# Graph network on one core: attention rounds with the edges on the partitions

**Profile.** One profiled execution on the slowest core, in us unless ns is written; L12 is line 12 of the kernel. 1 busy time (PEld: TensorE's weight loads), 2 busy tenths in 40 slices (PEclk: granted clock), 3 DMA queues, 4 the chain that ended last, 5 costly groups with the idle time before them and its releaser, 6 DMA issues.

```text
span 8515.5 us, 126671 instructions
## 1 busy us (share of the span) xinstructions
PE 4538.1 (53%) x23315; PEld 2677.5 (31%) x23315; DVE 3805.2 (45%) x5438; ACT 2055.2 (24%) x4885; POOL 5693.2 (67%) x5874
## 2 busy tenths in 40 slices
PE   1333326666665666665633333666656666566664
PEld 0111113444443444444322222333323333233332
DVE  4444448999995999996133332111111111111112
ACT  0111114444442444443111111111111111111111
POOL 4777766666664666664277775777767777677776
PEclk9999997666665666666555555556555655556555
DMA  3566645556653565564233332555535555355544
GB/s 98 157 157 157 161 121 124 130 131 129 131 130 82 131 129 130 130 129 88 80 65 66 66 65 64 114 111 111 113 85 114 110 113 112 85 113 112 112 111 87
DMA packets 1950134, 948.64 MB, mean 111 GB/s; under 512 B 1302696, under 2 KB 1788018, under 8 KB 1950066
## 3 DMA queue, kind: packets, MB, share of 16 engines
q1 hardware_dynamic: 1442706, 674.48, 33.2%
q0 software_dynamic: 187392, 193.93, 12.0%
q10 hardware_dynamic: 319968, 79.47, 4.1%
HBM read 694.44 MB, written 252.51 MB: 111 GB/s over the span
## 4 chain that ended last, share of the span: by engine, by line
PE 23%; issue 19%; POOL 8%; DVE 1%; DMA 1%; ACT 1%; POOLq 0%; ACTq 0%; DVEq 0%
POOL rows L762 8%; PE ps L932 6%; PE ps L907 6%; PE ps L903 5%; PE ps L940 2%; PE ps L491 1%; PE ps L542 1%; PE ps L484 0%; DMA rows<-src_table,idx 0%; POOL agg L772 0%; DMA states_sum<-hb 0%; DMA agg<-states_sum,last_i 0%; DVE gx L564 0%; DVE agg L597 0%; DVE gs L565 0%
## 5 line engine op out<-in xcount | busy, mean ns | idle before, releaser
L762 POOL DMA_INDIRECT rows<-src_table,idx x5656 | 5491.8, 971 | 2532.9 <-issue 1637.9
L893 PE MATMUL ps<-ident,rows 128*64 128x128 f32 x3232 | 772.2, 387 | 1489.6 <-issue 737.5
L1022 DVE TENSOR_TENSOR_SCAN st<-pen,st,ps 128x512 f32<-128x512 f32 x300 | 383.9, 1280 | 2593.7 <-PE ps L932 2593.7
L903 PE MATMUL ps<-ident,rows 128*128 128x128 f32 x1212 | 564.4, 466 | 1163.1 <-issue 1021.1
L940 PEld LDWEIGHTS ps<-ident,st 64*128 64x128 f32 (+2 forms) x4444 | 743.2, 213 | 948.4 <-issue 918.2
L918 PE MATMUL ps<-sel,win 128*97 128x128 fp8e4 x4848 | 524.1, 285 | 865.6 <-issue 844.7
L893 PEld LDWEIGHTS ps<-ident,rows 128*64 128x64 f32 x3232 | 453.1, 155 | 1614.7 <-issue 1455.8
L940 PE MATMUL ps<-ident,st 64*128 64x64 f32 (+2 forms) x4444 | 880.6, 348 | 23.8 <-DVE st L1022 23.8
L1022 DVE TENSOR_TENSOR_SCAN st<-sel,st,ps 64x512 f32<-64x512 fp8e4 x402 | 511.3, 1272 | 836.8 <-issue 418.3
L918 PEld LDWEIGHTS ps<-sel,win 128*97 128x97 bf16 x4848 | 457.8, 177 | 1001.7 <-issue 975.6
L926 PE MATMUL ps<-prod,eighth 97*97 97x512 f32 x808 | 719.5, 989 | 0.4 <-DVE prod L1057 0.4
(11 more groups left out here) (148 smaller groups left out, 4180.0 us busy)
## 6 DMA issues: line engine op xcount, KB each, us to landing
win<-dst_table SPq DMA_DIRECT2D x1616, 72.8 KB
win<-dst_table SPq DMA_DIRECT2D x2424, 48.0 KB
rows<-src_table,idx POOLq DMA_INDIRECT x5656
states_att<-hb SPq DMA_DIRECT2D x404, 194.0 KB
states_sum<-hb ACTq DMA_DIRECT2D x606, 128.0 KB
dst_b<-in_dst_row SPq DMA_DIRECT2D x202, 256.0 KB, 3.5
prev_b<-in_dst_prev SPq DMA_DIRECT2D x202, 256.0 KB, 4.1
states_sum<-hb SPq DMA_DIRECT2D x404, 128.0 KB
```

The costliest lines, as they stand in the source:

```text
L762: pool.indirect_dma_start(rows[:, s, j * D:(j + 1) * D], None, srcs[q.r], bass.IndirectOffsetOnAxis(ap=idx[:, s, j:j + 1], axis=0))\
L893: last = nc.tensor.matmul(bank(TURNED, s)[0:D, j * P:(j + 1) * P], rows[:, s, j * D:(j + 1) * D], ident[:, :], is_transpose=True, start=Tr ...
L903: nc.tensor.matmul(bank(TURNED, s)[:, at_j], rows[:, s, j * P:(j + 1) * P], ident[:, :], is_transpose=True, start=True, stop=False)
L1022: nc.vector.tensor_tensor_scan(st[0:w, s % V, :], d0, d1, init, op0, op1).then_inc(q.st_ready.sem, 1)
```

**Timings so far.**

| | us |
|---|---|
| median of three runs | 8520.07 (8518.89 to 8522.96) |
| the profiled execution | 8517.33, span 8515.5 |
| PE / PEld busy | 4538.1 / 2677.5 |
| DVE busy | 3805.2 |
| ACT busy | 2055.2 |
| POOL busy | 5693.2 |

**Reference program.**

```python
def _transformer_conv(x, src, dst, edge_attr, wq, bq, wk, bk, wv, bv, we, ws, bs, n_nodes):
    q, k, v, e = x @ wq + bq, x @ wk + bk, x @ wv + bv, edge_attr @ we
    ke = k[src] + e
    score = jnp.sum(q[dst] * ke, axis=-1) / jnp.sqrt(64.)
    a = jnp.exp(score - segment_max(score, dst)[dst])
    msg = (a / segment_sum(a, dst)[dst])[:, None] * (v[src] + e)
    return segment_sum(msg, dst) + x @ ws + bs
h1 = relu(_transformer_conv(x, ...)); h2 = relu(_transformer_conv(h1, ...))
return relu(concat([h1, h2]) @ skip_w + skip_b)
# whole: x = LN(x + gcn(x)); x = LN(x + attention(x)); x = LN(x + relational(x)); x = LN(x + edgeconv(x), 3 layers)
```

**Change tried.** In the attention rounds the edges now lie on the partitions. Gathered rows go straight into the operand of the product (with 32 turned edge attributes and a one beside them), and a score is the sum along a row. Four chunks (16 tiles) at a time, the scores are turned into 16 rows, where two short scans give each segment's maximum in its tile and a scan over the 16 tile ends carries the maximum on. The weights are turned back and multiplied into one-hot matrices; a matmul of each tile's rows with its one-hot matrix gives sums for 128 nodes, which VectorE adds to an accumulator of [97, 3328] in SBUF, at a column read from memory into a register, after scaling the old content by the `kept` factor. The states in memory and the gathers of them go for these rounds. Setup makes the penalties (`pens`, `row_pen`) that bound the segments. The diff, cut:

```diff
 # vector engine, attention rounds
                 def product(c, s, n):
-                    wait(dve, (q.query_ready, c + 1), (q.xe_ready, c + 1),
-                         (q.edge_ready[s], 16 * (n + 1)), (q.score_ready, c - V + 1))
-                    nc.vector.tensor_tensor(prod[:, s % V, :], bank(QUERY, s)[0:KA, :], xe[0:KA, s, :], ALU.mult)\
+                    wait(dve, (q.query_ready, c + 1), (q.edges_out, c + 1), (q.rows_ready[s], 16 * TC * (n + 1)),
+                         (q.scored, c))
+                    nc.vector.tensor_tensor(prod[:, :], ps[:, s % V, 0:TC * KA], xe_a[:, s, :], ALU.mult)\
                         .then_inc(q.prod_ready.sem, 1)
+                    wait(dve, (q.prod_ready, c + 1))
+                    o = (s % GC) * TC
+                    nc.vector.reduce_sum(score[:, s // GC, o:o + TC], prod[:, :].rearrange("p (j f) -> p j f", f=KA),
+                                         axis=AX.X).then_inc(q.scored.sem, 1)
+                def segments(c, s, n):                      # once in four chunks: 16 tiles, one per partition
+                    ...
+                    nc.vector.tensor_tensor_scan(tile_max[0:m, :], pens_sb[0:m, gs_, P:2 * P], score_t[0:m, :], -BIG,
+                                                 ALU.add, ALU.max).then_inc(q.scanned.sem, 1)
+                    wait(dve, (q.scanned, g + 1), (q.ref_ready, g))
+                    nc.vector.tensor_tensor_scan(seg_max[0:m, ::-1], pens_sb[0:m, gs_, 2 * P:P:-1], tile_max[0:m, ::-1],
+                                                 -BIG, ALU.add, ALU.max).then_inc(q.seg_ready.sem, 1)
+                def running(c, s, n):                       # once in four chunks: a scan, an add, a max and a
+                    ...                                     # subtract over [1, 16]
+                def differences(c, s, n):                   # once in four chunks
+                    ...
+                    nc.vector.scalar_tensor_tensor(ref[0:m, :], pens_sb[0:m, gs_, 0:P], run_t[0:m, :], seg_max[0:m, :],
+                                                   ALU.add, ALU.max).then_inc(q.ref_ready.sem, 1)
+                    wait(dve, (q.ref_ready, g + 1), (q.weight_turned, g))
+                    nc.vector.tensor_tensor(weight_t[0:m, :], score_t[0:m, :], ref[0:m, :], ALU.subtract)\
+                        .then_inc(q.diff_ready.sem, 1)
+                def hot(c, s, n):
+                    wait(dve, (q.weight_out, n * NS + s // GC + 1), (q.idx_ready, c + 1), (q.summed, c - V + 1))
+                    for j in range(TC):
+                        o = (s % GC) * TC + j
+                        last = nc.vector.tensor_scalar(weighted_hot[:, s % V, j * P:(j + 1) * P], iota_ps,
+                                                       at_node[:, s, j:j + 1], weight[:, s // GC, o:o + 1],
+                                                       ALU.is_equal, ALU.mult)
+                    last.then_inc(q.hot_ready.sem, 1)
                 def accumulate(c, s, n):
-                    wait(dve, (q.exp_ready, c + 1), (q.xe_ready, c + 1))
-                    nc.vector.tensor_tensor(msg[:, s % V, :], diff[:, s % V, :], xe[0:KA, s, :], ALU.mult)\
-                        .then_inc(q.msg_ready.sem, 1)
-                    wait(dve, (q.decay_ready, c + 1), (q.msg_ready, c + 1))
-                    scan(c, s, decay[:, s % V, :], msg[:, s % V, :], ALU.mult, ALU.add)
-                def maxima(c, s, n):                        # the running maximum by a scan over 512 edges,
-                    ...                                     # then three 97x512 operations
+                    _, begins = nc.values_load_multi_w_load_instructions(
+                        first_i[0:1, cols(c, TC)], engines=[mybir.EngineType.DVE],
+                        skip_runtime_bounds_check_because="setup puts every edge's node in [0, N] and pads with N")
+                    wait(dve, (q.summed, c + 1), (q.kept_out, n * NS + s // GC + 1))
+                    for j in range(TC):
+                        o = (s % GC) * TC + j
+                        of = acc[:, bass.ds(begins[j], P)]
+                        wait(dve, (q.added, TC * c + j))
+                        nc.vector.scalar_tensor_tensor(of, of, kept_part[:, s // GC, o:o + 1],
+                                                       ps[0:KA, V + s % V, j * P:(j + 1) * P], ALU.mult, ALU.add)\
+                            .then_inc(q.added.sem, 1)
-                    chunks(dve, q.steps, (0, product), (2, accumulate), (1, maxima))
+                    chunks(dve, q.steps, (1, segments), (2, differences), (0, product), (LS, hot), (LS + 1, accumulate),
+                           (1, running), ring=UA)             # LS = 6, UA = 12
 # tensor engine, attention rounds
                 def query(c, s, n):
+                    ...                                     # waits for edges and windows
+                    for j in range(TC):
+                        last = nc.tensor.matmul(edge_ps(s)[:, j * DE:(j + 1) * DE], edge_in[:, v, j * P:(j + 1) * P],
+                                                ident[0:DE, 0:DE], is_transpose=True, start=True, stop=True)
                     for j in range(TC):
                         for i in range(3):
-                            last = nc.tensor.matmul(bank(QUERY, s)[0:KA, j * P:(j + 1) * P],
-                                                    win_att(s, j)[:, i * KA:(i + 1) * KA],
-                                                    sel[:, s, j * P:(j + 1) * P], start=i == 0, stop=i == 2)
+                            last = nc.tensor.matmul(ps[:, s % V, j * KA:(j + 1) * KA], sel[:, v, j * P:(j + 1) * P],
+                                                    win_att(v, j)[:, i * KA:(i + 1) * KA], start=i == 0, stop=i == 2)
-                def score(c, s, n): ...                     # 97x97 by 97x512, float32
+                def turn_scores / turn_ends / turn_run / turn_weights   # small transposes, once in four chunks
+                def sums(c, s, n):
+                    wait(pe, (q.hot_ready, c + 1), (q.added, TC * (c - V + 1)))
+                    for j in range(TC):
+                        last = nc.tensor.matmul(ps[0:KA, V + s % V, j * P:(j + 1) * P], xe_a[:, s, j * KA:(j + 1) * KA],
+                                                weighted_hot[:, s % V, j * P:(j + 1) * P], start=True, stop=True)
+                    last.then_inc(q.summed.sem, 1)
-                    chunks(pe, q.steps, (0, turn), (0, query), (1, score), (3, back))
+                    chunks(pe, q.steps, (1, turn_scores), (2, turn_run), (0, query), (LS, sums), (1, turn_ends),
+                           (2, turn_weights), ring=UA)
 # gathers, attention rounds; the 25 gathers of the states at each round's end go
-                        pool.indirect_dma_start(rows[:, s, j * D:(j + 1) * D], None, srcs[q.r],
-                                                bass.IndirectOffsetOnAxis(ap=idx[:, s, j:j + 1], axis=0))
+                        pool.indirect_dma_start(xe_a[:, s, j * KA:j * KA + D], None, srcs[q.r],
+                                                bass.IndirectOffsetOnAxis(ap=idx_a[:, s, j:j + 1], axis=0))
 # scalar engine, attention rounds
-                    chunks(act, q.steps, (U, features), (0, indices), (U, penalty), (U + 2, exponentials),
-                           (U + 3, states_out))
+                    chunks(act, q.steps, (0, indices_att), (B + 2, kept), (B, edges_out), (B + 2, weights), ring=UA)
 # node phase after an attention round
-                    turn(lambda j: agg[:, b + j, 0:KA], KA, at(sd, g, "alpha"), q.dve)
-                    product(bank(1, u), D, [(of_group(KA), wvalue[r - 1][:, :]),
-                                            (of(xT if r == 1 else hT, D + 1), wself[r - 1][:, :])])
+                    product(bank(1, u), D + 1, [(lambda j: acc[:, (b + j) * P:(b + j + 1) * P], wvalue[r - 1][:, :])])
+                    product(bank(3, u), D, [(of(xT if r == 1 else hT, D + 1), wself[r - 1][:, :])])
```

More of the change, by code:

```diff
@@ L44 @@
 V = 2
+GC = 4
+GT = GC * TC
+NG = -(-C // GC)
+UA = 12
+NS = UA // GC
+B = 4
+TB = -(-T // P)
+PF = 2 * P + 1
 BIG = 1e38
@@ L91, in gnn_kernel @@
         wquery = [sb(f"wquery{l}", [D + 1, KA]) for l in range(2)]
-        wvalue = [sb(f"wvalue{l}", [KA, D]) for l in range(2)]
+        wvalue = [sb(f"wvalue{l}", [KA, D + 1]) for l in range(2)]
         wself = [sb(f"wself{l}", [D + 1, D]) for l in range(2)]
@@ L145, in gnn_kernel @@
[L145 to L149, removed]
+        edges_a = sb("edges_a", [P, 3 * U * EC])
+        rows = edges_a[:, 0:U * EC].rearrange("p (u f) -> p u f", u=U)
+        hb = edges_a[:, U * EC:2 * U * EC].rearrange("p (u f) -> p u f", u=U)
+        xe = edges_a[:, 2 * U * EC:3 * U * EC].rearrange("p (u f) -> p u f", u=U)
@@ new lines, in gnn_kernel @@
+        xe_a = edges_a[:, 0:UA * TC * KA].rearrange("p (u f) -> p u f", u=UA)
+        sel = sb("sel", [P, U, 3 * EC], f8)
```

(144 more changed lines are left out.)

347 lines of the change are left out of this document (210 added, 137 removed).

**Outcome.** Slower: a run takes 4.2% more time than it did.

The changed kernel takes 8883.21 us (median of 8 runs, 8877.13 to 8888.86), the one before 8522.39 us beside it. The ratio is 1.0424, 95% interval 1.0413 to 1.0435: 361 us slower, where 160 us less were forecast and 8740 us was the upper bound.

A forecast was written before the change was run, and what follows sets the result against it. VectorE was taken to pace the kernel before; chunks falling from 6.33 to 6.1 us save 93 us, state gathers and transposes about 80, setup some 15, in all about 160 us less: 8360 us, range 7960 to 8740.

The forecast's parts named there:

- the ring: Attention chunks: loop of one-hots, weighted sums (1.8 us), queries, product and one-hots beside VectorE's work, about 6 us a chunk.
- The bound on the kernel before: Attention rounds before the change: VectorE sets the pace of the 404 chunks, 6.33 us each.
- the floor of 5.0 us a chunk: GpSimd's gathers, kept by the change, allow 5.0 us a chunk, so at most 520 us can be won.
- The sum over VectorE, 5.9 us a chunk,: Changed attention chunk on VectorE: 3.8 us of wide operations, 0.9 us group work and round trips, 1.2 us register loads.
- The loads of the four window starts: Loads into VectorE's registers in each attention chunk: 1.2 us of SyncE's 1.65 us taken as exposed.
- The wait between two additions: Four accumulations of 0.28 us a chunk on VectorE, each behind the one before, with an estimated 0.1 us of wait.
- some of both adds up: Attention chunks: VectorE's 5.9 us and the loop of about 6 us beside it together give 6.1 us a chunk.
- The small operations done once in four chunks: A quarter of a group's ten small operations and its round trips to TensorE, estimated at 0.9 us a chunk.
- The way given for a slower end,: Attention chunks: register loads and short dependent operations exposed in full, 7 us a chunk, about 8720 us; slower had chance 0.32.
- The rest: Outside the chunks: 50 state gathers, stored states and some transposes go, about 80 us less; setup gains some 15 us.

**Why the prediction was wrong.**

The forecast was a small gain, 160 us, from attention chunks of 6.1 us in place of 6.33. The kernel became 361 us slower, since these chunks (512 edges each, 404 in two rounds) take 7.45 us on average.

**The main cause.** TensorE's instruction order ties each chunk's queries to work that VectorE has only just done, so VectorE's next product has to wait for a round trip through both engines. In a plain chunk VectorE's one-hots are followed by TensorE's sums (1.99 us), edge transposes (about 0.5) and queries (1.09), and only then VectorE's next product, row sum and one-hots (2.7 together with the handovers): a ring of 6.45 us, while VectorE's own work with its gaps is 5.4 us. Every fourth chunk the queries stand in addition behind the running maximum, an exponential and two small matmuls: 9.9 us. With the sums put one chunk later and the queries ahead of the running maximum, with ScalarE's order to match and no change to the work, the kernel took 8498.5 us, which is 385 us less and 0.24% below the kernel before. So undoing the order alone gives back more than the whole loss. Opening only the ring, by the later sums, took plain chunks from 6.45 to 5.37 us and the kernel to 8716.02 us. TensorE's granted clock of 0.52 makes its part of the ring long (1.99 us for sums that took 1.09 us in a stretch granted 1.00), but the new order gave its gain at 0.53, so a higher clock was not needed for it.

**The bound on the kernel before** was read rightly: VectorE paced the attention chunks at 6.3 us. So was the floor of 5.0 us a chunk that GpSimd's gathers set: with the later sums, and the additions in fixed places without waits between them, the kernel settled at 5.0 us a chunk, its gathers 0.30 us apart.

**The sum over VectorE, 5.9 us a chunk,** was 0.6 us too small, and so near only because two errors partly cancel. The loads of the four window starts into its registers were put at 1.2 us and cost nothing visible; they run under the one-hots. The wait between two additions was put at 0.1 us and is 0.54, so that four additions take 3.0 us and not 1.5. With the sums later and the queries ahead of the running maximum VectorE's chunk is 77.6 / 12 = 6.5 us, of which 3.3 / 12 = 0.3 us is the return of the loop. That is above the 6.3 us of the kernel before, so VectorE's own chain would have eaten the gain of the two rounds even without the ring: the forecast had them 93 us shorter, and with that order they are 51 us longer.

**The ring** through one-hots, sums, queries and product was seen and put at about 6 us (6.45 measured), a figure given without its terms. **The step that failed is how the parts were put together.** Ring and VectorE's chain were taken as two alternatives of about 6 us, "some of both adds up", 6.1 us. The small operations done once in four chunks were counted as a share of VectorE's work, 0.9 us a chunk, but they also hold TensorE's queries back, and so lie in series with the ring: (9.87 - 6.45) / 4 = 0.86 us on every chunk. A pass of the loop adds about 2.5 us per 12 chunks at its return (8.94 us against 6.4), 0.2 us a chunk. 6.4 + 0.86 + 0.2 = 7.46 us, against 7.45 measured, and 437 us more in the two rounds. Of the 530 us between that and the forecast for them (93 less), the order accounts for 386 and the chain of VectorE, sized too small, for the other 144.

**The way given for a slower end,** register loads and short dependent operations exposed in full, 7 us a chunk and 8720 us, had the direction but not the mechanism. Without register loads, addresses and gaps, but with the ring as it is, the kernel still took 8742.16 us. The dependent operations were half right: their gaps are long, and count once the ring is open.

**The rest** was near by luck: 80 us less between the rounds and 15 more in the setup, 65 less together, against 73 less in the traces (437 - 364). They show 61 less behind the two rounds, a first scan of the first round that comes 9 us later (139.1 against 130.2), and 21 less from there to the first attention product, which nothing in the forecast stood for.

**What to carry to other kernels.**

When work is moved between engines, write down each engine's instruction order over two successive chunks and follow every wait across them; a consumer placed in the same step as its producer closes a ring whose length is the sum of both engines' parts, however idle each looks. A gap that is large in the totals (658 us between the additions here) may be worth 141 us while another chain is longer and up to 792 us once that one is open, so edits are tried together as well as alone. Work done once in four chunks is charged by where it stands in the order, not by its length divided by four.

**What the runs showed of the hardware.**

An addition of VectorE at a computed address that waits for the addition ahead starts 0.54 us after that one has ended, and 0.1 us after it with a fixed address. Each of the 1616 additions at a computed address has two register steps and two asserts in VectorE's queue (3232 of each); the chain of waits has one such step of 0.19 us and one of 0.05 in each gap.

TensorE's eight matmuls of a chunk's sums take 1.99 us in a stretch granted 0.50 and 1.09 us in one granted 1.00. The granted clock does not always tell which: early in the changed kernel's first attention round, in a stretch granted 1.00, they took 2.02 us.

```profile
1319.46 2.02 PE L1115 MATMUL ps<-pen,edges_a 128*97 128x128 f32 x8 [5.95 <-DVE pen L1330]
```

At each of the 28 returns of the attention loops VectorE idles 3.0 to 3.7 us for nothing that the profile names, in the kernel with the sums later and the queries ahead of the running maximum:

```profile
2012.18 0.41 DVE L1284 TENSOR_TENSOR_SCAN tile_max<-pens_sb,ps 16x128 f32<-16x128 f32 x1 [3.31 <-issue]
```

The kernel before shows no such gap in loops of 4 chunks. Its instruction queue moved 43 packets against 264 now, of about 8 KB each:

```profile
q14 instruction: 43, 0.35, 0.0%
```

VectorE's loop body grew from 4 chunks and 44 instructions to 12 chunks and 444, waits not counted. The Trainium skill (Runtime: NRT & Kernel Launch, "Instruction fetch mechanics") says that a taken branch to a page outside the two that are held forces a fetch before execution can go on. The packets agree with it; no run here changed the size of the loop alone, so that cause is argued and not shown.
